# Whole-tile instructions over pairs of PSUM banks in a gated recurrence layer

### What does this kernel compute?

```python
xn = layernorm(x)                                   # (8, 4096, 1024)
# recurrent branch, H = 1536
gate = xn @ Wg.T;  u = xn @ Wi.T
y  = causal_depthwise_conv4(u) + conv_b
ig = sigmoid(y @ lru_Wi.T + bi);  rg = sigmoid(y @ lru_Wg.T + bg)
alpha = exp(-8 * softplus(lam) * rg)
beta  = sqrt(1 - alpha**2 + 1e-6)
h = scan(h[t] = alpha[t] * h[t-1] + beta[t] * ig[t] * y[t])
a = (gelu(gate) * h) @ Wo.T
# second branch
xr = mu_r * xn + (1 - mu_r) * xn_prev;  xk = mu_k * xn + (1 - mu_k) * xn_prev
f = sigmoid(xr @ W_r.T) * (relu(xk @ W_k.T)**2 @ W_v.T)
out = x + a + f
```

### Which lines change?

PSUM becomes 4 pairs of banks of 1024 columns. Both halves of a group fill one pair, and each instruction behind it takes the pair at once, in all stages (only the very last output tile is still handled in halves). The buffers keep roughly their bytes, with slots twice as wide and fewer (N_TMP 3 to 2, N_AL 6 to 3, N_TT 7 to 3, and so on); a batch is two tiles in place of four halves; the "sh" buffer has one slot in place of two. In the gate stage both halves of lwi come before both halves of lwg. In the first chunk only blocks 0 to 3 are transposed before the first group of u; blocks 4 and 5 come behind u's first half, 6 and 7 behind the gate's. GpSimd normalizes blocks 1, 3 and 5, each ahead of one of the first three weight loads that it issues.

```diff
-N_U, N_XT, N_XTN, N_XA, N_TMP, N_AL, N_TT, N_TG = 3, 3, 2, 10, 3, 6, 7, 2
-BATCHES = ((0, 4), (4, 8), (8, 12), (12, 16), (16, 20), (20, 22), (22, 24))
+N_U, N_XT, N_XTN, N_XA, N_TMP, N_AL, N_TT, N_TG = 2, 3, 2, 5, 2, 3, 3, 1
+BATCHES = ((0, 2), (2, 4), (4, 6), (6, 8), (8, 10), (10, 11), (11, 12))
...
-    psum = [stack.enter_context(nc.psum_tensor(f"pb{i}", [128, HT], F32))
-            for i in range(8)]
+    psum = [stack.enter_context(nc.psum_tensor(f"pb{i}", [128, T], F32))
+            for i in range(4)]
...
     def slot(buf, i, n):
-        return buf[:, (i % n) * HT:(i % n + 1) * HT]
+        return buf[:, (i % n) * T:(i % n + 1) * T]
...
+    def on_gpsimd(b):
+        return b in (1, 3, 5)
...
+    def on_vector(b):
+        return b in (2, 5)
...
         def group(c, n, nm, j, h, moving, ready):
...
-                mm = e.matmul(psum[n % 8][:, :], w[:, k * 128:(k + 1) * 128],
-                              moving(k), start=(k == 0), stop=(k == nk - 1))
+                mm = e.matmul(psum[n % 4][:, h * HT:(h + 1) * HT],
+                              w[:, k * 128:(k + 1) * 128], moving(k, h),
+                              start=(k == 0), stop=(k == nk - 1))
...
+        e.wait_ge(g_id, 2)
+        for b in range(4):
+            transpose_first(b)
...
+                    if c == 0 and j == 0 and h == 0:
+                        transpose_first(4)
+                        transpose_first(5)
+                    group(c, 2 * j + 1, "wg", j, h,
+                          lambda k, h: xnv(c, k, h * HT, HT), None)
+                    if c == 0 and j == 0 and h == 0:
+                        transpose_first(6)
+                        transpose_first(7)
...
+            shift_r(c, 0)
+            shift_r(c, 1)
+            for j in range(NH):
+                recur(c, j)
+                if j + 2 < ND:
+                    shift_r(c, j + 2)
...
+        def root(c, j):
+
+            i = 12 * c + j
+            b = slot(tmp, j, N_TMP)
             e.wait_ge(a_al, i + 1)
-            if q >= N_TMP:
+            if j >= N_TMP:
                 e.wait_ge(v_gh, i - N_TMP + 1)
...
+                for j in range(lo, hi):
+                    gates(c, j)
+                    if j < ND:
+                        shift_r(c, j)
+                for j in range(lo, hi):
+                    root(c, j)
...
+        def normalize_first(b):
+            e.wait_ge(v_ln, b + 1)
+            if b >= N_XTN:
+                e.wait_ge(p_t, b - N_XTN + 1)
+            e.tensor_scalar(normal(b), tokens(0, b), rstd[:, b:b + 1], nmr[:, b:b + 1],
+                            ALU.mult, ALU.add).then_inc(g_xtn, 1)
...
                 if c == 0 and m < 3:
 
-                    e.wait_ge(d_f[(4, 6, 7)[m]], 16)
+                    normalize_first((1, 3, 5)[m])
+                    e.wait_ge(d_f[(2, 4, 7)[m]], 16)
```

More of the change, by code:

```diff
@@ L32 @@
 }
[L36 to L44, removed]
+P_K, P_L, P_TAIL = 24, 32, 56
 def tail_steps():
-    steps = [[("r", j, h) for j in range(AHEAD) for h in range(2)]]
+    steps = [[("r", j) for j in range(AHEAD)]]
     for s in range(ND + LAG):
         step = []
[L52 to L56, removed]
+        if s < ND:
+            step.append(("v", s))
+        if s + AHEAD < ND:
+            step.append(("r", s + AHEAD))
         if s >= LAG:
-            step += [("o", s - LAG, 0), ("o", s - LAG, 1)]
+            step.append(("o", s - LAG))
         steps.append(step)
@@ L65, with first_done, pair_done @@
 LN_SETS = ((0, 3), (3, 4), (4, 7), (7, 8))
-G_T = {}
+P_T = {}
 for _step in TAIL:
     for _t in _step:
-        G_T[_t] = G_TAIL + len(G_T)
-T_G = {n: t for t, n in G_T.items()}
-NG = G_TAIL + len(G_T)
+        P_T[_t] = P_TAIL + len(P_T)
+T_P = {n: t for t, n in P_T.items()}
+NP = P_TAIL + len(P_T)
+NG = 2 * NP
+def first_done(n):
+    if n < P_K:
+        return 4 * (n // 2) + n % 2 + 1
+    return 2 * n + 1
+def pair_done(n):
+    if n < P_K:
+        return 4 * (n // 2) + n % 2 + 3
+    return 2 * n + 2
 def weight_order():
@@ L77, in weight_order @@
     for j in range(NH):
-        o += [("wi", j, g_u(j, 1)), ("wg", j, g_g(j, 1))]
-    o += [("wk", j, G_K + 2 * j + 1) for j in range(ND)]
+        o += [("wi", j, 2 * j), ("wg", j, 2 * j + 1)]
+    o += [("wk", j, P_K + j) for j in range(ND)]
     for j in range(NH):
-        o += [("lwi", j, G_L + 4 * j + 2), ("lwg", j, G_L + 4 * j + 3)]
+        o += [("lwi", j, P_L + 2 * j), ("lwg", j, P_L + 2 * j + 1)]
     for step in TAIL:
-        for kind, j, h in step:
-            if h == 0:
-                o.append(("w" + kind, j, G_T[kind, j, 1]))
+        o += [("w" + kind, j, P_T[kind, j]) for kind, j in step]
     return o
@@ L124, in build_program @@
     xtn = sb("xtn", [128, N_XTN * D], BF16)
[L125 to L130, removed]
+    xa = sb("xa", [128, N_XA * T], F32)
+    tmp = sb("tmp", [128, N_TMP * T], F32)
+    al = sb("al", [128, N_AL * T], F32)
+    sh = sb("sh", [128, T], F32)
+    tt = sb("tt", [128, N_TT * T], F16)
+    tg = sb("tg", [128, N_TG * T], F16)
     cv = sb("cv", [128, 112], F32)
@@ L162, in build_program @@
     g_id = sem("g_id")
+    g_xtn = sem("g_xtn")
     v_ms = sem("v_ms")
@@ L205, in half, with tile, xnv @@
         return buf[:, j * T + h * HT: j * T + (h + 1) * HT]
+    def tile(buf, j):
+        return buf[:, j * T:(j + 1) * T]
     def slot(buf, i, n):
-        return buf[:, (i % n) * HT:(i % n + 1) * HT]
-    def xnv(c, j, h, back=0):
-        b = j * XP + 16 + h * HT - back
-        return xn[c % 2][:, b:b + HT]
+        return buf[:, (i % n) * T:(i % n + 1) * T]
+    def xnv(c, j, lo, n):
+        b = j * XP + 16 + lo
+        return xn[c % 2][:, b:b + n]
     def xn_tiles(c, lo, hi, col, n):
@@ L248, in tokens_landed, with normalized, first_evicted, evict_first @@
             e.wait_ge(d_xt[n % N_XT], landed(n, N_XT))
-    def on_vector(b, k):
-        return k == 1 and b % 2 == 1
+    def on_gpsimd(b):
+        return b in (1, 3, 5)
+    def normalized(e, c, b):
+        i = NB * c + b
+        if c == 0 and on_gpsimd(b):
+            e.wait_ge(g_xtn, (b + 1) // 2)
+        elif c == 0:
+            e.wait_ge(a_xtn, len([t for t in range(b + 1) if not on_gpsimd(t)]))
+        else:
+            e.wait_ge(a_xtn, i + 1 - 3)
+    def on_vector(b):
+        return b in (2, 5)
     EV = {}
     for b in range(NB):
[L255 to L267, removed]
+        EV[b] = 1 + len([t for t in EV if on_vector(t) == on_vector(b)])
+    def first_evicted(e, b):
+        e.wait_ge(v_ev if on_vector(b) else a_ev, EV[b])
+    def evict_first(e, b):
+        e.wait_ge(p_t, b + 1)
+        src = psum[2 + b % 2].rearrange("p (j n) -> p j n", j=ND)
+        dst = xn_tiles(0, 0, ND, 16 + b * BT, BT)
+        if on_vector(b):
             e.tensor_copy(dst, src).then_inc(v_ev, 1)
@@ L280, in xn_landed @@
         if c == 0:
-            for b, k in ((4 * h + 3, 0), (4 * h + 3, 1)):
-                first_evicted(e, b, k)
+            for b in ((2, 3), (5, 7))[h]:
+                first_evicted(e, b)
             return
@@ L320, in group, with transpose_first @@
             for k in range(nk):
-                if j == 0 and ready is not None:
+                if j == 0 and h == 0 and ready is not None:
                     ready(k)
-                mm = e.matmul(psum[n % 8][:, :], w[:, k * 128:(k + 1) * 128],
-                              moving(k), start=(k == 0), stop=(k == nk - 1))
+                mm = e.matmul(psum[n % 4][:, h * HT:(h + 1) * HT],
+                              w[:, k * 128:(k + 1) * 128], moving(k, h),
+                              start=(k == 0), stop=(k == nk - 1))
             mm.then_inc(p, 1)
-        e.wait_ge(g_id, 2)
-        for b in range(NB):
-            e.wait_ge(a_xtn, b + 1)
+        def transpose_first(b):
+            normalized(e, 0, b)
+            if b >= 2:
+                first_evicted(e, b - 2)
             for j in range(ND):
[L331 to L334, removed]
+                mm = e.matmul(psum[2 + b % 2][:, j * BT:(j + 1) * BT],
                               normal(b)[:, j * 128:(j + 1) * 128], ident[:, :],
                               start=True, stop=True)
-                if q == 3:
-                    mm.then_inc(p_t, 1)
+            mm.then_inc(p_t, 1)
+        e.wait_ge(g_id, 2)
+        for b in range(4):
+            transpose_first(b)
         for c in range(NCH):
@@ L342, in tensor_program @@
                     if j == 0:
-                        if c == 0 and h == 0:
-                            first_evicted(e, 5, 0)
-                            first_evicted(e, 5, 1)
                         xn_landed(e, c, h)
-                    group(c, g_u(j, h), "wi", j, h, lambda k: xnv(c, k, h), None)
-                    group(c, g_g(j, h), "wg", j, h, lambda k: xnv(c, k, h), None)
+                    group(c, 2 * j, "wi", j, h,
+                          lambda k, h: xnv(c, k, h * HT, HT), None)
@@ L360, in tensor_program @@
```

(263 more changed lines are left out.)

156 lines of the change are left out of this document (74 added, 82 removed).

### What does the profiler show before the change?

How to read it: one execution, slowest core, us unless ns; L and a number is a source line. 1 busy time by engine, 2 the same in 40 slices (tenths; PEclk the granted TensorE clock), 3 DMA queues, 4 the chain that set the end, 5 groups by cost and what they waited for, 6 DMA issues and landing times.

```text
span 1406.0 us, 21416 instructions; the slowest of 8 cores (1399.4 to 1406.0 us)
## 1 busy us (share of the span) xinstructions
PE 1348.7 (96%) x6208; PEld 609.3 (43%) x6208; DVE 809.8 (58%) x1188; ACT 824.3 (59%) x1320; POOL 171.2 (12%) x326
## 2 busy tenths in 40 slices
PE   3999989999999999999999999998999999999998
PEld 2444434434444444444444444443444444444444
DVE  5873177773387336865348715778446840667733
ACT  6766578761176768783037687787204766787610
POOL 1111010011111101101111110101111111101110
PEclk9999999999999999999999999999999999999999
DMA  8889995768522662347852274225875222223573
GB/s 224 173 165 153 190 227 130 159 89 166 179 97 76 143 199 72 75 68 95 192 171 76 75 188 154 68 57 87 131 173 180 75 84 88 87 69 50 73 144 121
DMA packets 92034, 176.58 MB, mean 126 GB/s; under 512 B 34064, under 2 KB 34064, under 8 KB 91920
## 3 DMA queue, kind: packets, MB, share of 16 engines
q0 software_dynamic: 35328, 100.68, 36.3%
q1 hardware_dynamic: 56592, 74.52, 18.6%
HBM read 181.46 MB, written 34.60 MB: 154 GB/s over the span
## 4 chain that ended last, share of the span: by engine, by line
PE 75%; ACT 9%; DVE 8%; issue 6%; DMA 2%; ACTq 0%; DVEq 0%; SPq 0%
PE pb L323 75%; DVE tmp L453 3%; DMA xn<-xtn 2%; ACT tt L656 2%; DVE tmp L440 2%; DVE tmp L443 2%; ACT L656 1%; ACT tg L661 1%; ACT tmp L683 1%; DVE bst L385 1%; ACT sh L585 1%; ACT xtn L555 1%; ACT tmp L685 1%; ACT L693 0%; DMA xt_sb<-xt 0%
## 5 line engine op out<-in xcount | busy, mean ns | idle before, releaser
L323 PE MATMUL pb<-y,ring 128*128 128x512 bf16 x2304 | 504.2, 382 | 16.0 <-ACT tt L656 16.0
L323 PEld LDWEIGHTS pb<-y,ring 128*128 128x128 bf16 x2304 | 226.1, 98 | 293.5 <-issue 26.4
L323 PE MATMUL pb<-xn,ring 128*128 128x512 bf16 x1536 | 332.7, 379 | 0.0
L323 PE MATMUL pb<-xs,ring 128*128 128x512 bf16 x1024 | 231.7, 381 | 0.9 <-ACT tt L656 0.9
L323 PEld LDWEIGHTS pb<-xn,ring 128*128 128x128 bf16 x1536 | 150.5, 98 | 181.3 <-issue 0.6
L427 DVE SCALAR_TENSOR_TENSOR tmp<-u,cv,tmp 128x512 f32<-128x512 bf16 x192 | 144.0, 750 | 71.1 <-ACT tmp L615 61.0
L323 PE MATMUL pb<-gg,ring 128*128 128x512 bf16 x768 | 169.0, 379 | 0.0
L609 ACT ACTIVATE u<-pb 128x512 bf16<-128x512 f32 x96 | 57.2, 595 | 184.5 <-PE pb L323 184.5
L323 PEld LDWEIGHTS pb<-xs,ring 128*128 128x128 bf16 x1024 | 100.8, 98 | 123.9 <-issue 5.3
L323 PE MATMUL pb<-ka,ring 128*128 128x512 bf16 x512 | 124.5, 390 | 15.4 <-ACT tt L656 8.9
L416 DVE SCALAR_TENSOR_TENSOR xs<-xn,cv,sh 128x512 bf16<-128x512 bf16 x64 | 47.8, 750 | 145.2 <-ACT sh L585 145.2
(11 more groups left out here) (66 smaller groups left out, 1097.1 us busy)
## 6 DMA issues: line engine op xcount, KB each, us to landing
xa<-x SPq DMA_DIRECT2D x64, 256.0 KB, 7.0
out<-xa SPq DMA_DIRECT2D x64, 256.0 KB, 3.9
xt_sb<-xt SPq DMA_DIRECT2D x27, 512.0 KB, 7.0
ring<-lwi_s POOLq DMA_DIRECT2D x36, 384.0 KB, 3.4
ring<-lwg_s POOLq DMA_DIRECT2D x36, 384.0 KB, 3.4
ring<-wo POOLq DMA_DIRECT2D x32, 384.0 KB, 6.0
ring<-wi_s POOLq DMA_DIRECT2D x36, 256.0 KB, 2.9
ring<-wg_s POOLq DMA_DIRECT2D x36, 256.0 KB, 2.9
```

What stands on the lines that cost most here:

```text
L323: mm = e.matmul(psum[n % 8][:, :], w[:, k * 128:(k + 1) * 128], moving(k), start=(k == 0), stop=(k == nk - 1))
```

### What were the times without the change?

| what | value |
|---|---|
| time, median of 3 runs | 1403.94 us (lowest 1403.82) |
| profiled execution | 1407.5 us, its slowest core's span 1406.0 us (cores 1399.4 to 1406.0 us) |
| PE (TensorE) busy | 1348.7 us, 96% of the span |
| DVE (VectorE) busy | 809.8 us, 58% |
| ACT (ScalarE) busy | 824.3 us, 59% |
| POOL (GpSimd) busy | 171.2 us, 12% |
| the chain that ended last | PE 75%, ACT 9%, DVE 8%, issue 6%, DMA 2% |

### What was expected?

The prediction took TensorE to set the time, with only its standstills to be won: 1404 us less 20 us of waits for the tanh and 5 us at the start gives 1379 us, stated as 1378 us, range 1364 to 1394.

### What happened to the run time?

Faster: a run takes 2.9% less time than it did.

The kernel after takes 1365.47 us (median), the kernel before 1405.66 us in the same runs: a ratio of 0.9713, 95% interval 0.9682 to 0.9745. The slowest core's span falls from 1406.0 to 1365.3 us.

A forecast was written before the change was run, and what follows sets the result against it.

The forecast's parts named there:

- TensorE's waits for the tanh: TensorE stands still 25.8 us behind the gates' first tanh, 6.5 us behind the tail's; some 20 of 32.3 us expected back.
- the DMA limits the first chunk: First chunk: DMA share 0.97, ScalarE waits for transposes only the DMA can speed up, so not all 32.3 us return.
- the in-batch wait: ScalarE's roots lose 85.0 us waiting for the scan; with two slots and two-tile batches no root waits inside its batch.
- the fourth root and the recurrence of the first: With batches of four halves and three slots, the fourth root waits for the recurrence of its batch's first.
- whole tiles lower the fixed costs: ScalarE: one Identity over 1024 takes 1.23 us, two over 512 2 x 0.774 us; some 0.3 us less per pair.
- ScalarE's batch: ScalarE needs about 16 us of the 20.8 us that TensorE spends on a batch of 96 matmuls.
- The term for the start: Start, first matmul of u at 29.34 us: put some 5 us earlier, with three normalizations off ScalarE.
- the idle time could be filled for nothing: Start: block 3 leaves PSUM at 21.9 us, so the first half's u and gate can run where TensorE idles.
- The way to a slower end: GpSimd over 5 us per normalization, weights held back, PSUM pairs waiting for VectorE: near 1412 us; slower by over 2%: 0.05.
- within 2%: Whole kernel: chance 0.48 that its time stays within 2% of the kernel before.
- faster by over 2%: Whole kernel: chance 0.47 that it becomes faster by over 2%.

### Why was the prediction right on the sign and the waits, and 13 us short?

The main cause of the gain is that ScalarE's roots (the square and square root behind the gates) no longer wait for VectorE's scan of their own batch: 85.0 us of such waits before, none after. The kernel before with nothing changed but a fourth tmp slot (and one al slot less) had 12.9 us of them and took 1365.96 us, a ratio of 0.9713 (0.9696 to 0.9731); the whole change took 1365.47 us, 0.9713 (0.9682 to 0.9745). Conversely the kernel after with such a wait put back (the second root of a batch waits for the scan of the first), and all its whole-tile instructions kept, took 1396.95 us, 0.9943 (0.9925 to 0.9962).

The mechanism is a budget per batch of the gate stage. TensorE needs 96 x 0.216 = 20.7 us; where ScalarE needs more, the banks fill and TensorE stops. The first three columns of numbers are steady batches of the second chunk, then its whole gate stage on the slowest core, in us, and the ratio to the kernel before:

| kernel | ScalarE's work | its wait for scans | sum | gate stage | ratio of times |
|---|---|---|---|---|---|
| before | 18.9 | 4.1 | 23.0 | 128.7 | 1 |
| before with a fourth slot | 18.9 | 0.5 | 19.4 | 124.3 | 0.9713 |
| after | 16.1 | 0 | 16.1 | 124.3 | 0.9713 |
| after, wait put back | 15.9 | 6.2 | 22.2 | 131.7 | 0.9943 |
| after, wait back and halves on ScalarE | 18.0 | 5.3 | 23.3 | 137.3 | 1.0179 |

In the last row ScalarE also does the gate stage in halves again. The budget tells which kernels stall, not by how much: the kernel before has the second longest sum and only the third longest gate stage. Two things may lengthen the stage in the last two rows. One batch of the chunk waits about 10 us, behind VectorE's statistics of the next chunk, and the first square root comes some 26 us after the stage's start, against 24 us before. Neither was tested by itself.

Step by step:

- That the gain lies in TensorE's waits for the tanh was right. I expected some 20 of 32.3 us back; 29.1 came back (3.2 us are left). The term was too small because I held that the DMA limits the first chunk. On seven of the eight cores it doesn't: there the first gate stage takes 124.3 to 124.4 us, the same as the later ones. On the slowest core it does: ScalarE waits 18.1 us for transposes there, and the stage takes 129.4 us.
- That the in-batch wait was the reason was right. Which roots wait was read only in part. The prediction named the fourth root and the recurrence of the first; the code has that wait, but the waits that end last are the third root's for the scan of the first and the fourth's for the scan of the second, 1.8 and 2.3 us.
- That whole tiles lower the fixed costs was true, and ScalarE's batch was forecast well (about 16 us; 18.9 us of work became 16.1). They were counted as part of the gain, though, and they brought none by themselves: with the waits gone the halves also fit into 20.7 us.
- The term for the start, 5 us, measured nothing: from the first transpose to the end of the first u stage 101.1 us before and 101.7 us after on the slowest cores, and the kernel with all transposes put ahead of u again took 1367.01 us against 1365.47. The step that failed is that the idle time could be filled for nothing. Only 16 of the stage's 384 matmuls could go ahead, which is 3.5 us of work at 0.216 us each. The first eight take 3.24 us where eight later ones take 1.89 us; the transposes of blocks 4 and 5 stand behind them in TensorE's order (25.88 us, though block 4 was normalized at 21.65 us), and with them the next normalizations, since there are two slots. When the second half starts, at 32.46 us and after one more stall, the granted clock of this core is at the lower of its two levels, 1.2 GHz (0.51 of 2.4 GHz from 32.4 to 35.9 us), which costs about 1.7 us more.
- A term was missing: after a stall TensorE often runs slow for a while. The gate stages and the tails lost 18.3 + 22.9 = 41.2 us, of which waits are 29.1; the other 12.1 us is matmul time. In these stages the granted clock falls to its lower level seven times in the kernel before and once in the kernel after, and each fall costs about 1.7 us.

So 29.1 + 12.1 - 0.6 = 40.6 us, about the difference of the spans (1406.0 - 1365.3 = 40.7), against the 25 us forecast. That the time still fell into the stated range, 1.5 us from its lower end, owes something to luck: the waits and the clock gave 21 us more than their term, the start 5 us less, and the chances had "within 2%" a little ahead of "faster by over 2%". The way to a slower end didn't come: GpSimd took 1.19 us for a normalization, not the 5 that no row had given, and TensorE has no wait for VectorE in its list.

### What carries over to other kernels?

Where one engine feeds another in batches, add up its batch, work and waits apart, and compare it with the batch of the engine that sets the pace: in these runs a saving below that was worth nothing (19.4 and 16.1 us of ScalarE per batch gave the same time), and above it the excess came back in every batch. Look first for a wait inside the batch that a single further buffer slot removes; here one slot of 2 KB per partition, taken from another buffer, did what a rewrite of all stages did. Early work in a gap is free only if nothing that others wait for stands behind it in the same queue.

### What did the runs show of the hardware?

Stalls cost more than their length. TensorE in the kernel before (start, us, instruction [idle before]), two batches of the first chunk, then the second chunk, then the granted clock of a stretch in the first chunk's tail (columns: length, busy, PEclk, DMA share, GB/s):

```profile
208.49 20.88 PE L323 MATMUL pb<-y,ring 128*128 128x512 bf16 x96 [2.08 <-ACT tt L656]
231.46 22.57 PE L323 MATMUL pb<-y,ring 128*128 128x512 bf16 x96 [2.09 <-ACT tt L656]
...
595.82 22.57 PE L323 MATMUL pb<-y,ring 128*128 128x512 bf16 x96 [2.56 <-ACT tt L656]
...
627.13 1.89 PE L323 MATMUL pb<-ka,ring 128*128 128x512 bf16 x8 [1.84 <-ACT tt L656]
...
636.61 2.33 PE L323 MATMUL pb<-ka,ring 128*128 128x512 bf16 x8 [2.41 <-ACT tt L693]
638.73 3.18 PE L323 MATMUL pb<-xs,ring 128*128 128x512 bf16 x8
...
284.00:290.00 6.00, 3.58 (x10) 0.72 0.44 65
```

After a stall of 2.56 us the next 96 matmuls take 22.57 us where 20.88 us is usual, and after one of 2.41 us sixteen take 1.73 us more than twice 1.89; in the stretch 284 to 290 us, which holds another stall of 2.42 us, the mean granted clock is 0.72 of 2.4 GHz, so it was at the lower level, 1.2 GHz, for part of it. Such a drop costs about 1.7 us on top of the wait, and it doesn't follow every stall: none after the 1.84 us at 627.13, none after 2.08 us at 208.49, but one after 2.09 us at 231.46. So the length of a stall alone doesn't tell here whether a drop follows. In the kernel before with the fourth slot, and in the kernel after on seven cores, every gate stage takes 124.3 to 124.4 us and every tail 96.7 to 96.9 us.

At full clock (2.4 GHz, granted clock 1.00) a matmul of 512 columns takes 0.216 us (124.48 us for 576). The Trainium skill, "TensorE: Matmul & The Clock Gate", section "Wait — 56ns, not 53.3ns?", gives 215.7 ns from start to start at 2.4 GHz; by that the trace agrees.

A change from ScalarE's square to its square root costs 1.28 us of table load and little else: in the kernel after the square ends at 523.89 us, the load starts at 523.96 and the square root at 525.26. The Trainium skill, "ScalarE: Activation LUTs", section "What ACT_TABLE_LOAD costs", gives about 1283 ns for the load, with which the trace agrees, and some 1380 ns of drain more, which this trace doesn't show.

An instruction over 1024 is not twice one over 512: the square takes 1.04 us in the kernel after and 0.61 us in the kernel before, VectorE's scan 2.35 against 1.28 us.
